# Hawk and channel-mix block: later chunks normalized by feature, with rows of means and 1/std sent through HBM

### What is the reference?

```python
def layer(x):                                   # x: 4096 x 1024
    m = mean(x, -1); v = var(x, -1)
    xn = (x - m) / sqrt(v + 1e-5)               # layernorm per token
    # recurrent branch
    gate = xn @ Wg.T;  u = xn @ Wi.T            # 1024 -> 1536
    y = causal_depthwise_conv4(u) + conv_b
    ig = sigmoid(y @ lru_Wi.T + bi); rg = sigmoid(y @ lru_Wg.T + bg)
    alpha = exp(-8 * softplus(lam) * rg)
    h = scan(alpha, sqrt(1 - alpha**2 + 1e-6) * ig * y)
    attn = (gelu(gate) * h) @ Wo.T              # 1536 -> 1024
    # channel mix with the token before
    xr = mu_r * xn + (1 - mu_r) * shift(xn);  xk = mu_k * xn + (1 - mu_k) * shift(xn)
    ffn = sigmoid(xr @ W_r) * (square(relu(xk @ W_k)) @ W_v)
    return x + attn + ffn
```

### Which lines change?

For the later chunks the normalization moves from tokens to features. VectorE still takes statistics from token rows, for all eight blocks of the next chunk (three before the recurrence, five in it), and one Sqrt and one reciprocal give all 1/std. SyncE then writes the means and the 1/std, four bytes at a time, to a scratch row in HBM (`rows`), reads each row back broadcast over 128 partitions into two slots of `al`, and loads `x` by features into the slots of `xt`. VectorE subtracts the mean row and multiplies by the 1/std row (`normalize`), one feature tile per step of the tail. ScalarE's normalizations and the transposing transfers of the later chunks are gone.

In the first chunk GpSimd normalizes all eight blocks, each after a weight issue; the scales come in five sets instead of eight; ScalarE does all evictions; the four PSUM tiles become one tensor, and a transposed block goes to banks chosen by `first_banks`. For every chunk the first two feature tiles of u and gate are done as four first halves and then four second halves (`A_ORDER`). The Exp and Ln of `lam` move behind the first chunk's u and gate.

```diff
 
 TAIL = tail_steps()
 
-LN_SETS = ((0, 3), (3, 4), (4, 7), (7, 8))
+LN_FIRST = ((0, 1), (1, 3), (3, 5), (5, 7), (7, 8))
+
+A_ORDER = [(k, j, h) for h in range(2) for j in range(2) for k in "ug"]
+A_ORDER += [(k, j, h) for j in range(2, NH) for h in range(2) for k in "ug"]
 P_T = {}
 for _step in TAIL:
     for _t in _step:
@@ -63,17 +66,15 @@
 NG = 2 * NP
 
 
-def first_done(n):
+def half_done(n, h):
 
     if n < P_K:
-        return 4 * (n // 2) + n % 2 + 1
-    return 2 * n + 1
+        return A_ORDER.index(("ug"[n % 2], n // 2, h)) + 1
+    return 2 * n + h + 1
 
 
 def pair_done(n):
...
+    ms_d = nc.dram_tensor("ms_s", [2 * NCH, T], F32, kind="Internal")
...
-    psum = [stack.enter_context(nc.psum_tensor(f"pb{i}", [128, T], F32))
-            for i in range(4)]
+    pb = stack.enter_context(nc.psum_tensor("pb", [128, 4 * T], F32))
+    psum = [pb[:, i * T:(i + 1) * T] for i in range(4)]
...
+    def xt_use(c, i):
+        return 16 * (c - 1) + i
+
+    def xt_slot(n):
+        return xt[:, (n % N_XT) * D:(n % N_XT + 1) * D]
...
+    def normalized(e, b):
+
+        e.wait_ge(g_xtn, b + 1)
+
+    def first_banks(b):
+
+        banks = pb.rearrange("p (b j n) -> p b j n", b=8, j=4)
+        if b < 4:
+            lo = 4 + 2 * (b % 2)
+            return banks[:, lo:lo + 2]
+        return banks[:, 1:4:2]
+
+    def first_set(b):
+
+        return [lo <= b < hi for lo, hi in LN_FIRST].index(True) + 1
+
+    def later_set(c):
+        return len(LN_FIRST) + c
+
+
+    mean_row, rstd_row = al[:, 0:T], al[:, T:2 * T]
+
+    def xn_ready(e, c, j, h):
+
         if c == 0:
-            e.wait_ge(d_f[b], 16)
+            e.wait_ge(a_ev, 4 * h + 4)
         else:
-            n = NB * (c - 1) + b
-            e.wait_ge(d_xt[n % N_XT], landed(n, N_XT))
-
-    def on_gpsimd(b):
-        return b in (1, 3, 5)
-
-    def normalized(e, c, b):
-
-        i = NB * c + b
-        if c == 0 and on_gpsimd(b):
-            e.wait_ge(g_xtn, (b + 1) // 2)
-        elif c == 0:
-            e.wait_ge(a_xtn, len([t for t in range(b + 1) if not on_gpsimd(t)]))
-        else:
-            e.wait_ge(a_xtn, i + 1 - 3)
-
-    def on_vector(b):
-        return b in (2, 5)
-
-    EV = {}
-    for b in range(NB):
-        EV[b] = 1 + len([t for t in EV if on_vector(t) == on_vector(b)])
-
-    def first_evicted(e, b):
-
-        e.wait_ge(v_ev if on_vector(b) else a_ev, EV[b])
-
-    def evict_first(e, b):
-
-        e.wait_ge(p_t, b + 1)
-        src = psum[2 + b % 2].rearrange("p (j n) -> p j n", j=ND)
-        dst = xn_tiles(0, 0, ND, 16 + b * BT, BT)
-        if on_vector(b):
-            e.tensor_copy(dst, src).then_inc(v_ev, 1)
-        else:
-            e.activation(dst, src, AF.Copy).then_inc(a_ev, 1)
-
-    def ln_set(c, b):
-
-        if c == 0:
-            return b + 1
-        return NB + 4 * (c - 1) + [lo <= b < hi for lo, hi in LN_SETS].index(True) + 1
-
-    def xn_landed(e, c, h):
-
-        if c == 0:
-            for b in ((2, 3), (5, 7))[h]:
-                first_evicted(e, b)
-            return
-        for b in (4 * h + 2, 4 * h + 3):
-            n = NB * (c - 1) + b
-            e.wait_ge(d_tp[n % N_XTN], landed(n, N_XTN))
+            e.wait_ge(v_xn, 8 * (c - 1) + j + 1)
...
         def transpose_first(b):
 
-            normalized(e, 0, b)
-            if b >= 2:
-                first_evicted(e, b - 2)
+            normalized(e, b)
+            if b >= 5:
+                e.wait_ge(a_ev, b)
+            elif b >= 2:
+                e.wait_ge(a_ev, b - 1)
             for j in range(ND):
-                mm = e.matmul(psum[2 + b % 2][:, j * BT:(j + 1) * BT],
+                mm = e.matmul(first_banks(b)[:, j // 4, j % 4, :],
                               normal(b)[:, j * 128:(j + 1) * 128], ident[:, :],
                               start=True, stop=True)
             mm.then_inc(p_t, 1)
@@ -355,23 +343,20 @@
         for b in range(4):
             transpose_first(b)
         for c in range(NCH):
-            for j in range(NH):
-                for h in range(2):
-                    if j == 0:
-                        xn_landed(e, c, h)
-                    group(c, 2 * j, "wi", j, h,
-                          lambda k, h: xnv(c, k, h * HT, HT), None)
-                    if c == 0 and j == 0 and h == 0:
+            for kind, j, h in A_ORDER:
+                if c == 0 and h == 0 and j < 2:
+
+                    first = 2 * j + (kind == "g")
+                    if first == 1:
                         transpose_first(4)
+                    elif first == 2:
                         transpose_first(5)
-                    group(c, 2 * j + 1, "wg", j, h,
-                          lambda k, h: xnv(c, k, h * HT, HT), None)
-                    if c == 0 and j == 0 and h == 0:
                         transpose_first(6)
+                    elif first == 3:
                         transpose_first(7)
-
-                        first_evicted(e, 5)
-                        first_evicted(e, 7)
+                group(c, 2 * j + (kind == "g"), "wi" if kind == "u" else "wg", j, h,
+                      lambda k, h: xnv(c, k, h * HT, HT),
+                      lambda k: xn_ready(e, c, k, h))
...
-                e.wait_ge(a_sd, ln_set(c - 1, b))
-                e.wait_ge(v_ln, ln_set(c - 1, b))
+                e.wait_ge(v_ln, later_set(c - 1))
+                e.wait_ge(d_ms, 32 * (c - 1))
             e.wait_ge(v_bs, 2 * i + 2)
             e.bn_aggr(mv[:, 2 * b:2 * b + 2], st).then_inc(v_mv, 1)
 
-        def scales(c, lo, hi):
-
-            e.wait_ge(v_mv, NB * c + hi)
-            e.wait_ge(a_sd, ln_set(c, lo))
-            if c > 0:
-                for b in range(lo, hi):
-                    normalized(e, c - 1, b)
+        def scales_first(lo, hi):
+
+            e.wait_ge(v_mv, hi)
+            e.wait_ge(a_sd, first_set(lo))
             e.reciprocal(rstd[:, lo:hi], sd[:, lo:hi]).then_inc(v_rs, 1)
-            e.wait_ge(v_rs, ln_set(c, lo))
+            e.wait_ge(v_rs, first_set(lo))
             e.scalar_tensor_tensor(nmr[:, lo:hi], mv[:, 2 * lo:2 * hi:2], -1.0,
                                    rstd[:, lo:hi], ALU.mult, ALU.mult
                                    ).then_inc(v_ln, 1)
+
+        def scales(c):
+
+            e.wait_ge(a_sd, later_set(c))
+            if c == 1:
+                e.wait_ge(g_xtn, NB)
+            e.reciprocal(rstd[:, :], sd[:, :]).then_inc(v_ln, 1)
+
+        def normalize(c, j):
+
+            i = 8 * (c - 1) + j
+            n = xt_use(c, NB + j)
+            xt_landed(e, n)
+            e.wait_ge(d_row, 32 * c)
+            e.tensor_sub(xt_slot(n), xt_slot(n), mean_row).then_inc(v_xc, 1)
+            e.wait_ge(v_xc, i + 1)
+            e.tensor_mul(xnv(c, j, 0, T), xt_slot(n), rstd_row).then_inc(v_xn, 1)
...
-        stats(0, 0)
+
+        due = []
         for b in range(NB):
-            if b + 1 < NB:
-                stats(0, b + 1)
-            scales(0, b, b + 1)
-            if b >= 1 and on_vector(b - 1):
-                evict_first(e, b - 1)
+            stats(0, b)
+            if due:
+                scales_first(*due.pop())
+            due += [t for t in LN_FIRST if t[1] == b + 1]
+        scales_first(*due.pop())
...
-                scales(c + 1, 0, 3)
-                stats(c + 1, 3)
-                scales(c + 1, 3, 4)
...
-                if j == 4:
-                    stats(c + 1, 4)
-                elif j == 5:
-                    stats(c + 1, 5)
-                    stats(c + 1, 6)
-                elif j == 7:
-                    scales(c + 1, 4, 7)
-                elif j == 10:
-                    stats(c + 1, 7)
+                if 2 <= j < 7:
+                    stats(c + 1, j + 1)
+                elif j == 9:
+                    scales(c + 1)
             for s, step in enumerate(TAIL):
                 for kind, j in step:
                     if kind == "v":
                         gated(c, j)
                     elif kind == "o":
                         output(c, j)
-                if not last and s == 1:
-                    scales(c + 1, 7, 8)
+                if not last and 1 <= s < 9:
+                    normalize(c + 1, s - 1)
...
     def scalar_program(e):
-        def normalize(c, b):
-            i = NB * c + b
-            e.wait_ge(v_ln, ln_set(c, b))
-            if i >= NB + N_XTN:
-                n = i - NB - N_XTN
-                e.wait_ge(d_tp[n % N_XTN], landed(n, N_XTN))
-            elif i >= N_XTN:
-                e.wait_ge(p_t, i - N_XTN + 1)
-            e.activation(normal(b), tokens(c, b), AF.Identity,
-                         bias=nmr[:, b:b + 1], scale=rstd[:, b:b + 1]
-                         ).then_inc(a_xtn, 1)
-
-        def deviation(c, lo, hi):
-
-            e.wait_ge(v_mv, NB * c + hi)
-            if c > 0:
-                e.wait_ge(v_rs, ln_set(c - 1, hi - 1))
+        def evict_first(b):
+
+            e.wait_ge(p_t, b + 1)
```

(265 more changed lines are left out.)

### Where does the old version spend its time?

The page is one execution under the profiler, slowest core; times in us unless marked ns, Lnnn a source line. Parts: engine busy times, 40 slices in busy tenths (PEclk is TensorE's granted clock), DMA queues, the critical chain, the costliest instruction groups (busy, mean ns, idle before and its releaser), DMA issues.

```text
span 1365.3 us, 18126 instructions; the slowest of 8 cores (1359.9 to 1365.3 us)
## 1 busy us (share of the span) xinstructions
PE 1337.4 (98%) x6208; PEld 607.1 (44%) x6208; DVE 728.3 (53%) x691; ACT 713.9 (52%) x767; POOL 174.8 (13%) x329
## 2 busy tenths in 40 slices
PE   3999999999999999999999999999999999999999
PEld 2444344444444444444444444444444444444444
DVE  4664067753276427874337624678335740676633
ACT  5656487740065767782026476866104655878300
POOL 2111010111111111111111111011111111101110
PEclk9999999999999999999999999999999999999999
DMA  8889999778532572347842274235775233223573
GB/s 200 196 164 149 182 191 208 172 100 167 177 99 76 124 231 72 74 77 119 182 170 78 78 186 158 77 64 91 132 184 175 78 89 97 72 80 53 82 144 119
DMA packets 82938, 176.37 MB, mean 129 GB/s; under 512 B 33056, under 2 KB 33056, under 8 KB 82848
## 3 DMA queue, kind: packets, MB, share of 16 engines
q0 software_dynamic: 35328, 100.68, 38.0%
q1 hardware_dynamic: 47520, 74.52, 18.9%
HBM read 181.46 MB, written 34.60 MB: 158 GB/s over the span
## 4 chain that ended last, share of the span: by engine, by line
PE 95%; DMA 2%; ACT 1%; issue 1%; DVE 1%; SPq 0%; DVEq 0%; ACTq 0%
PE pb L338 95%; DMA xn<-xtn 2%; DVE bst L410 0%; DMA xt_sb<-xt 0%; ACT xtn L570 0%; ACT xn L290 0%; ACT L579 0%; ACT al L642 0%; PE pb L349 0%; SPq L816 0%; ACT L664 0%; SPq L843 0%; ACT tt L664 0%; ACT sd L579 0%; DVE rstd L426 0%
## 5 line engine op out<-in xcount | busy, mean ns | idle before, releaser
L338 PE MATMUL pb<-y,ring 128*128 128x512 bf16 x2304 | 499.8, 380 | 3.2 <-ACT tt L664 3.2
L338 PEld LDWEIGHTS pb<-y,ring 128*128 128x128 bf16 x2304 | 225.7, 98 | 276.6 <-issue 5.9
L338 PE MATMUL pb<-xn,ring 128*128 128x512 bf16 x1536 | 335.5, 381 | 4.9 <-ACT xn L290 4.9
L338 PEld LDWEIGHTS pb<-xn,ring 128*128 128x128 bf16 x1536 | 150.8, 98 | 188.0 <-issue 9.1
L338 PE MATMUL pb<-xs,ring 128*128 128x512 bf16 x1024 | 226.2, 379 | 0.0
L449 DVE SCALAR_TENSOR_TENSOR tmp<-u,cv,tmp 128x1024 f32<-128x1024 bf16 x96 | 123.3, 1285 | 119.8 <-ACT tmp L620 114.7
L615 ACT ACTIVATE u<-pb 128x1024 bf16<-128x1024 f32 x48 | 49.3, 1026 | 257.7 <-PE pb L338 257.7
L338 PE MATMUL pb<-gg,ring 128*128 128x512 bf16 x768 | 169.0, 379 | 0.0
L338 PEld LDWEIGHTS pb<-xs,ring 128*128 128x128 bf16 x1024 | 100.2, 98 | 120.8
L700 ACT ACTIVATE tt<-pb 128x1024 f16<-128x1024 f32 x32 | 32.3, 1023 | 165.0 <-PE pb L338 165.0
L439 DVE SCALAR_TENSOR_TENSOR xs<-xn,cv,sh 128x1024 bf16<-128x1024 bf16 x32 | 41.1, 1285 | 143.1 <-ACT sh L599 143.0
(11 more groups left out here) (69 smaller groups left out, 955.2 us busy)
## 6 DMA issues: line engine op xcount, KB each, us to landing
xa<-x SPq DMA_DIRECT2D x32, 512.0 KB, 8.2
out<-xa SPq DMA_DIRECT2D x31, 512.0 KB, 5.8
xt_sb<-xt SPq DMA_DIRECT2D x27, 512.0 KB, 6.8
ring<-lwi_s POOLq DMA_DIRECT2D x36, 384.0 KB, 3.4
ring<-lwg_s POOLq DMA_DIRECT2D x36, 384.0 KB, 3.4
ring<-wo POOLq DMA_DIRECT2D x32, 384.0 KB, 5.7
ring<-wi_s POOLq DMA_DIRECT2D x36, 256.0 KB, 3.0
ring<-wg_s POOLq DMA_DIRECT2D x36, 256.0 KB, 2.9
```

Of the source, the lines that this page charges most:

```text
L338: mm = e.matmul(psum[n % 4][:, h * HT:(h + 1) * HT], w[:, k * 128:(k + 1) * 128], moving(k, h), start=(k == 0), stop=(k == nk - 1))
```

### What were the times without the change?

| what | value |
|---|---|
| time, median of 3 (lowest to highest) | 1365.67 us (1363.53 to 1371.39) |
| the profiled execution's own time | 1366.91 us |
| its span, core 3, the slowest | 1365.3 us |
| spans of cores 0, 1, 2 | 1359.9, 1361.8, 1360.5 us |
| spans of cores 4, 5, 6, 7 | 1361.2, 1361.1, 1361.2, 1362.1 us |
| mean granted TensorE clock, core 3 / the others | 0.998 / 0.999 to 1.000 |
| TensorE busy | 1337.4 us, 98% |
| VectorE / ScalarE / GpSimd busy | 728.3 / 713.9 / 174.8 us |
| share of the chain that ended last | PE 95%, DMA 2%, ACT 1% |

### What was predicted before the run?

TensorE was taken as the bound, already fed almost everywhere; 1365.7 us less 3 to 4 for core 3's lag and less 5 in the opening gave 1357.5 us, range 1351 to 1366.

### Faster or slower?

Run time went up by 4.1%.

The kernel became slower: 1426.55 us median (six runs), against 1364.85 us for the kernel before in the same runs, a ratio of 1.0412 with a 95% interval of 1.0366 to 1.0458. One of the six, at 1519.79 us, fell in a slower state with a lower granted clock on four cores and is left out of the ratio; the other five took 1415.92 to 1429.02 us. The profiled execution took 1429.02 us, with spans of 1406.2 to 1427.5 us on the eight cores; every core lost, and all at a mean granted TensorE clock of 0.978 to 0.987.

What follows compares the result with a forecast made beforehand.

Steps and rivals of the forecast that it cites:

- the delivery of the rows: Later chunks' tails: row stores and broadcasts were taken to arrive in time, with no term in the sum.
- It costs nothing if the rows arrive in time: Sixteen added VectorE passes per later chunk, 20 us in a half-idle 97 us tail, cost nothing given timely rows.
- named way to slower: Late rows block VectorE ahead of the gated product; TensorE loses 7 us in each of three tails: about 1378 us, chance 0.08.
- some 34 us for stores and broadcasts: In the slower case, four-byte row stores and broadcasts take some 34 us instead of the 22 us available.
- a 512 KB load at 8.2 us: Added feature loads are of the residual's size, median 8.2 us, and start early.
- 22 us between the last scale and the first use: Tails of later chunks: 100 matmuls at 0.217 us give the rows 22 us to arrive.
- The opening's 5 us: First chunk's opening: 32 matmuls of 512 columns done at about 32 us instead of 36.9, 5 us gained on all cores.
- The 3 to 4 us of core 3: Removing TensorE's 3.2 us wait for a tanh brings core 3, about 4 us behind, level: 3 to 4 us gained.
- sixteen more VectorE passes per chunk: Each later chunk's tail: about 1.22 us per pass, 20 us in all, hidden where VectorE is half idle.

### Why was the prediction wrong?

The main cause: the means and the 1/std go to HBM in 2,048 four-byte pieces per later chunk, and these writes drain so slowly, and hold up other transfers so much, that the rows reach VectorE late. VectorE then stands in front of its first subtraction, with the gated product that empties a PSUM tile of v behind it, and TensorE runs out of PSUM tiles. That happens in the tail (the last part of a chunk, with r, v and the output projection) of three chunks, for 48.6 us in all on the slowest core. With the same rows stored in 32-byte pieces, the same loads and as many passes, the kernel took 1364.33 us instead of 1426.55, a ratio to the kernel before of 0.9987 (0.9972 to 1.0002) instead of 1.0412.

The step that failed: the forecast put the delivery of the rows at nothing in its sum. It measured 48.6 us of waits behind the gated product on the slowest core, and 36.5 to 54.1 on the eight cores.

- **"It costs nothing if the rows arrive in time" was right, and the condition failed.** The forecast was 1357.5 us, and late rows were its named way to slower, at 8% and 1378 us. The mechanism was that one; chance and size were off. It had some 34 us for stores and broadcasts and a loss of 7 us per tail. In the second and third tail 28 to 42 us passed between the first store and the first subtraction, near the 34, and TensorE lost 2.8 to 16.9; in the first, 42 to 58 us passed and it lost 16.4 to 29.2.
- **The store was never priced.** The kernel before has no four-byte write to HBM, so no row bounded it, and the 34 us had none; the one transfer among the rows, a 512 KB load at 8.2 us, says nothing of 1,024 pieces. On the slowest core the two 4 KB stores took 20.9 and 33.5 us (median), and in 32-byte pieces 1.4 and 1.5. The page's count of packets under 512 bytes shows the pieces: 14,432 after and 9,056 with the 32-byte rows, and the difference of 5,376 is six stores times 1,024 less 128. The Trainium skill, page "DMA: Bandwidth & Descriptors", section "Rules for kernel authors", says that a last dimension that is not contiguous lowers to one descriptor per element; that count agrees.
- **The time to hide it was close.** The forecast had 22 us between the last scale and the first use. On the slowest core the store was issued at 264.3 us and VectorE was free for the subtraction at 281.6, 17 us later; PSUM tiles in hand bring what can be hidden to some 26 us. With four-byte rows issued 11 to 16 us sooner the waits of the second and third tail fell from 9.9 and 16.3 us to at most 2.8 on the slowest core; in the first, where loads filled the queues, the stores landed when they had before, and the kernel still took a ratio of 1.0292.
- **The pieces were taken for a delay only; they are a load as well.** Four-byte stores that nobody waited for, added to the 32-byte kernel, made it 1406.99 us (ratio to before 1.0304), and broadcasts of 512 KB took 17.0 us instead of 6.6. Written to SBUF instead, as many pieces landed in 9.1 us and the time was 1363.51 (ratio 0.9977). In the changed kernel, from 290 to 317 us on the slowest core, the weights' queue held the DMA engines for 84.3% of the time with 2.11 MB; before it needed 51.4% for as much. The Trainium skill's same page, section "Specifications", puts a read-modify-write behind transfers under 512 bytes. That bears on the slowness of four bytes in HBM; no run here shows that step itself, and 128 pieces of 32 bytes, also under it, landed in 1.4 us.
- **The clock added to it.** The slowest core's span grew by 62.2 us. Its waits in the tails are 48.6 and 7.4 us, the old wait of 3.2 is gone, the opening's waits are 1.5 us longer, and TensorE's busy time for the same 6,208 matmuls rose by 7.7 us (1337.4 to 1345.1), which sums to 62.0. The rise lies in the two groups of matmuls that follow the waits, with 7.5 and 2.7 us more; the others together fell by 2.5. After the longest wait the granted clock was 0.66 from 326 to 332 us, and 16 matmuls took 5.57 us that take 3.62 elsewhere.
- **The opening's 5 us were mis-sized.** The estimate had block 3 normalized at 18.3 us and 32 matmuls of 512 columns done at 32; the slowest core had 21.88 and about 37.9. Compared core by core, TensorE was through u and gate 0.8 us sooner (mean of eight). GpSimd, idle for 3.51 us, waited for a later token block that gates a weight issue, ahead of block 3 in its order. With that order turned round in the 32-byte kernel TensorE was through u and gate 1.7 us sooner than without (mean of eight).
- **The 3 to 4 us of core 3 were one execution's.** The wait for the tanh was on core 3 of the profiled run alone. In 17 runs of the kernel before, the slowest core's span had a median of 1363.2 us and the middle core's 1361.3: 2 us were there to win. The 32-byte kernel, without that wait, did not win them: its medians are 1362.5 and 1360.3, and in its profiled execution another core lagged, with a wait of 4.7 us in the first tail.
- **Right:** sixteen more VectorE passes per chunk cost nothing that the time shows, even at 2.00 us each, as the 32-byte kernel has them.

Open is whose pieces hold up whose transfers. On core 1, whose own stores had landed at 634.2 us, the broadcast issued then reached VectorE only at 656.1. From 640 to 645 us its DMA engines, 73% busy, moved 11 GB/s, all of it weights: nothing of its own SyncE queue moved. On core 7 stores were under way until 652, by its own clock. Writes of other cores would explain it, but no run kept them apart. Open is also whether the size of the pieces, their number or the interleaving of neighbouring words from different partitions makes the writes to HBM slow; the 32-byte rows change all three.

### What carries over to other kernels?

Before a small tensor goes through HBM, count its contiguous pieces: a row gathered from 128 partitions should leave each partition as one run, and the consumer should do the reordering by its access pattern. Price a store that has no row by a measurement, not by the nearest large transfer, and ask besides what other transfers lose while it drains. A lag of one core in one profiled execution is no cost to be won back until other runs show it too.

### What did the runs show of the hardware that was not expected?

- 1,024 four-byte writes to HBM, with eight cores doing the same, took 21 to 50 us (medians on single cores; the quickest 9.1), and engines 88 to 90% busy then moved 41 to 79 GB/s, most of their time in packets of other transfers. As many pieces into SBUF took 9.1 us (median), and 128 pieces of 32 bytes to HBM 1.4.
- VectorE reads a broadcast f32 row with a step of 32 bytes at 2.00 us per 1,024 elements instead of 1.22, as the 32-byte rows need it. The timeline of the kernel with spare HBM stores, core 4:

```profile
300.08 2.00 DVE L437 TENSOR_TENSOR xt_sb<-xt_sb,al 128x1024 f32<-128x1024 f32 x1 [18.38 <-DMA al<-ms_s]
302.18 2.00 DVE L440 TENSOR_TENSOR xn<-xt_sb,al 128x1024 bf16<-128x1024 f32 x1
```
